# Two attention passes over a sorted edge list: 16 chunks instead of 9 fetched row by row from SyncE

**Trace summary.** How to read it: one execution, slowest core, us unless ns; L and a number is a source line. 1 busy time by engine, 2 the same in 40 slices (tenths; PEclk the granted TensorE clock), 3 DMA queues, 4 the chain that set the end, 5 groups by cost and what they waited for, 6 DMA issues and landing times.

```text
span 7611.8 us, 94392 instructions
## 1 busy us (share of the span) xinstructions
PE 3918.4 (51%) x22163; PEld 3625.7 (48%) x22163; DVE 3705.6 (49%) x9532; ACT 2934.2 (39%) x5708; POOL 4413.3 (58%) x4683
## 2 busy tenths in 40 slices
PE   4544444444445444444444444454666666666666
PEld 3443443443334343343434343443666666666666
DVE  3333333333334443333333333343777777777777
ACT  2222222222223243333333333343555555555555
POOL 5665655655556465555555555554666666666663
PEclk6556556556655555555555555555555555555555
DMA  5222222222222122222222222221222222222221
GB/s 124 62 50 50 50 51 50 50 50 50 50 49 54 39 53 49 47 50 50 46 50 48 49 50 47 50 53 51 77 74 77 74 74 77 74 74 77 74 74 52
DMA packets 334163, 447.03 MB, mean 59 GB/s; under 512 B 143370, under 2 KB 235602, under 8 KB 333372
## 3 DMA queue, kind: packets, MB, share of 16 engines
q0 software_dynamic: 149536, 217.14, 14.6%
q10 hardware_dynamic: 25824, 132.87, 5.6%
q1 hardware_dynamic: 158588, 94.96, 4.9%
HBM read 408.54 MB, written 40.09 MB: 59 GB/s over the span
## 4 chain that ended last, share of the span: by engine, by line
issue 31%; SPq 31%; DVE 20%; another core or an unknown queue 12%; PE 2%; ACT 2%; DVEq 0%; DMA 0%; ACTq 0%; POOLq 0%
SPq L1079 15%; SPq L1075 5%; DVE most L1449 4%; SPq L1048 3%; DVE psum L1444 3%; SPq L1063 2%; SPq L1043 2%; DVE psum L1764 2%; DVE psum L1774 2%; DVE prob L1710 2%; DVE near L1758 2%; SPq L1032 1%; SPq L1116 1%; DVE low L1699 1%
## 5 line engine op out<-in xcount | busy, mean ns | idle before, releaser
L1193 POOL DMA_INDIRECT rows<-tab,idx_now x4623 | 4364.1, 944 | 3108.8 <-issue 1358.3
L2318 PE MATMUL psum<-share,rows 128*65 128x76 f32 (+10 forms) x6204 | 1183.2, 378 | 58.4 <-issue 57.2
L1444 DVE TENSOR_TENSOR_SCAN psum<-cut,psum 48x224 f32<-48x224 bf16 (+3 forms) x524 | 450.2, 882 | 1524.8 <-remote 501.3
L2445 PE MATMUL psum<-own,hot_t 112*128 112x64 f32 x3126 | 691.8, 419 | 855.7 <-DVE mix L1716 759.0
L2318 PEld LDWEIGHTS psum<-share,rows 128*65 128x65 f32 x6204 | 1077.5, 221 | 79.7 <-issue 72.6
L2445 PEld LDWEIGHTS psum<-own,hot_t 112*128 112x128 f32 x3126 | 669.8, 328 | 881.4 <-issue 646.2
L2299 PE MATMUL psum<-ident,most 48*128 48x48 f32 (+1 forms) x524 | 171.9, 426 | 1462.2 <-issue 1040.4
L2299 PEld LDWEIGHTS psum<-ident,most 48*128 48x128 f32 (+1 forms) x524 | 129.9, 307 | 1507.3 <-issue 1069.4
L1962 ACT ACTIVATE psum<-logit 128x48 f32<-128x48 f32 (+1 forms) x262 | 56.0, 214 | 1814.7 <-DVE logit L1474 1472.4
L2461 PE MATMUL psum<-hot,prob 128*128 128x112 f32 x3120 | 666.2, 408 | 4.6 <-DVE prob L1710 4.6
L2461 PEld LDWEIGHTS psum<-hot,prob 128*128 128x128 f32 x3120 | 646.6, 318 | 4.8 <-DVE prob L1710 4.8
(11 more groups left out here) (284 smaller groups left out, 6174.6 us busy)
## 6 DMA issues: line engine op xcount, KB each, us to landing
rel_t<-rel_row ACTq DMA_DIRECT2D x128, 672.0 KB
rows<-tab,idx_now POOLq DMA_INDIRECT x4623
rel_t<-rel_runs ACTq DMA_DIRECT2D x64, 672.0 KB
side_room<-tab SPq DMA_DIRECT2D x2304, 0.3 KB
own<-tab SPq DMA_DIRECT2D x262, 63.0 KB
cut<-cut_row SPq DMA_DIRECT2D x130, 120.2 KB
tab<-row SPq DMA_DIRECT2D x130, 112.0 KB
tab<-row SPq DMA_DIRECT2D x130, 63.0 KB
```

The lines of the kernel that those rows point to most:

```text
L1193: nc.gpsimd.indirect_dma_start(rows_of[p][:, G * c.s + j, 0:D] if raw else rows_of[p][:, G * c.s + j, :], None, x if raw else halves[p], b ...
L1444: done = nc.vector.tensor_tensor_scan(running, cuts[:, 0:-1], values, NEG, ALU.add, ALU.max)
L2318: done = nc.tensor.matmul(summed[:, :, LO[j]:HI[j]], chunk_rows(c, j)[:, 0:D + 1], of[:, j, :, 0:SUBS[j]], start=not opened, stop=j == chu ...
L2445: done = nc.tensor.matmul(added3[:, j, :], hot_t[k][:, P * j:P * j + P], own3[c.s][:, 0:D], start=True, stop=True)
```

**Old kernel.**

| what | value |
|---|---|
| time, median of 3 runs | 7602.82 us (7594.73 to 7610.74) |
| the profiled execution | 7613.76 us, span 7611.8 us |
| busy, PE | 3918.4 us (51%) |
| busy, DVE | 3705.6 us (49%) |
| busy, ACT | 2934.2 us (39%) |
| busy, POOL | 4413.3 us (58%) |
| chain that ended last | issue 31%, SPq 31%, DVE 20%, another core or an unknown queue 12% |
| gathers, L1193 | x4623, 944 ns mean |
| side rows, L1079 | x2304, 0.3 KB each |
| granted TensorE clock, mean | 0.584 |

**Computes.**

```python
def _gat(x, src, dst, W, att_src, att_dst, bias, n):
    xw = (x @ W).reshape(n, H, D)
    a_src = jnp.einsum('nhc,hc->nh', xw, att_src)
    a_dst = jnp.einsum('nhc,hc->nh', xw, att_dst)
    logits = jax.nn.leaky_relu(a_src[src] + a_dst[dst], NEG_SLOPE)
    m = jax.ops.segment_max(logits, dst, num_segments=n)
    ex = jnp.exp(logits - m[dst])
    s = jax.ops.segment_sum(ex, dst, num_segments=n)
    alpha = ex / (s[dst] + EPS)
    msg = xw[src] * alpha[..., None]
    out = jax.ops.segment_sum(msg, dst, num_segments=n)
    return out.mean(axis=1) + bias

...
    h = jax.nn.relu(_gat(x, src, dst, W1, ...) + (x @ lW1 + lb1))
    out = _gat(h, src, dst, W2, ...) + (h @ lW2 + lb2)
...
    x = _layernorm(x + gat_layer(x))        # passes 0 and 1
    x = _layernorm(x + edge_softmax(x))     # pass 2
```

**Change tried.** Sixteen chunks, twelve of unit 117 and four of unit 118, are fetched row by row in each of passes 0 and 1, 21 or 22 rows in each of units 6 to 101, where before it was nine chunks of unit 123 in units 6 to 113. Units 114 to 119, formerly the last turn of every engine's loop over units, are written out. The code is made general in the pass (for pass 2 the number of side chunks is 0, so its branches add nothing).

```diff
-    SIDE, SIDES, SIDE_W = NU - 8, 9, 71
-    SIDE_LOOPS = 2
-    SIDE_TURNS = (NU - RING) // RING // SIDE_LOOPS - (1 if SIDE_LOOPS == 2 else 0)
-    SIDE_STEP = SIDES * P // (SIDE_LOOPS * SIDE_TURNS)
+    SIDE = NU - 14
+    SIDES, SIDE_W = (16, 16, 0), (71, 71, 131)
+    SIDE_LOOPS, SIDE_TURNS = (4, 4, 1), (4, 4, 0)
+    LOOPED = (NU - RING) // RING - 2
...
-            with eng.Fori(1, (NU - RING) // RING) as q:
+            with eng.Fori(1, 1 + LOOPED) as q:
                 for s in range(RING):
                     yield Unit(q, s)
-            for u in range((NU - RING) // RING * RING, end):
+            for u in range(RING * (1 + LOOPED), end):
                 yield Unit(u // RING, u % RING)
...
             def fetch_side_rows(p, c, h):
 
-                if SIDE_STEP == P:
-                    k, r0 = c.q - 1, 0
-                else:
-                    k, r0 = c.q - 1 - SIDE_TURNS * h, SIDE_STEP * h
-                t0, t1 = [SIDE_STEP * (c.s + i) // RING for i in range(2)]
-                at = SIDE_STEP * (c.q - 1 - SIDE_TURNS * h)
-                _, nodes = nc.values_load_multi_w_load_instructions(side_src[h:h + 1, bass.ds(at + t0, t1 - t0)],
+                block, each = P // SIDE_LOOPS[p], SIDES[p] // SIDE_TURNS[p]
+                turn = c.q - 1 - SIDE_TURNS[p] * h
+                t0, t1 = [each * block * (c.s + i) // RING for i in range(2)]
+                at = each * block * turn
+                _, nodes = nc.values_load_multi_w_load_instructions(side_home[p][h:h + 1, bass.ds(at + t0, t1 - t0)],
                                                                     engines=(mybir.EngineType.SP,))
                 for t, node in zip(range(t0, t1), nodes):
-                    r = r0 + t
-                    sp.dma_start(side_rows[r:r + 1, bass.ds(k, 1), 0:SIDE_W].rearrange("p a w -> p (a w)"),
-                                 tab[p][bass.ds(node, 1), HALF:HALF + SIDE_W]).then_inc(side_in[p], 16)
+                    r = block * h + t % block
+                    row = side_rows[p][r:r + 1, bass.ds(each * turn + t // block, 1), 0:SIDE_W[p]].rearrange("p a w -> p (a w)")
+                    at_w = HALF if p < 2 else 4 * D - SIDE_W[p]
+                    sp.dma_start(row, tab[p][bass.ds(node, 1), at_w:at_w + SIDE_W[p]]).then_inc(side_in[p], 16)
 
-            def units_aside():
+            def units_aside(p):
...
-                for h in range(SIDE_LOOPS):
-                    with sp.Fori(1 + SIDE_TURNS * h, 1 + SIDE_TURNS * (h + 1)) as q:
+                for h in range(SIDE_LOOPS[p]):
+                    with sp.Fori(1 + SIDE_TURNS[p] * h, 1 + SIDE_TURNS[p] * (h + 1)) as q:
                         for s in range(RING):
                             yield Unit(q, s), h
-                for u in range(RING * (1 + SIDE_TURNS * SIDE_LOOPS), NU):
+                if SIDE_TURNS[p] * SIDE_LOOPS[p] < LOOPED:
+                    with sp.Fori(1 + SIDE_TURNS[p] * SIDE_LOOPS[p], 1 + LOOPED) as q:
+                        for s in range(RING):
+                            yield Unit(q, s), None
+                for u in range(RING * (1 + LOOPED), NU):
                     yield unit(u), None
...
-                    for j in range(beside(c) if p < 2 else 0, chunks(c)):
+                    for j in range(beside(p, c), chunks(c)):
                         if p < 2 and j == G - 1 and not c.below(RING):
                             pool.wait_ge(sums_ready, n - RING + 2)
```

More of the change, by code:

```diff
@@ L112, in build @@
     assert 4 * ZEROED == P + LATE * W and ZEROED <= P
-    SIDE, SIDES, SIDE_W = NU - 8, 9, 71
-    SIDE_LOOPS = 2
-    SIDE_TURNS = (NU - RING) // RING // SIDE_LOOPS - (1 if SIDE_LOOPS == 2 else 0)
-    SIDE_STEP = SIDES * P // (SIDE_LOOPS * SIDE_TURNS)
-    assert SIDE_LOOPS * SIDE_TURNS * SIDE_STEP == SIDES * P and P % SIDE_STEP == 0 and GW <= SIDE_W <= HALF
-    assert SIDES <= 2 * G and SIDE_TURNS * SIDE_STEP <= G * D
+    SIDE = NU - 14
+    SIDES, SIDE_W = (16, 16, 0), (71, 71, 131)
+    SIDE_LOOPS, SIDE_TURNS = (4, 4, 1), (4, 4, 0)
+    SIDE_ROOM = max(n * (HALF if p < 2 else 131) for p, n in enumerate(SIDES))
+    LOOPED = (NU - RING) // RING - 2
+    assert RING * (1 + LOOPED) <= SIDE - 2 and all(a * b <= LOOPED for a, b in zip(SIDE_LOOPS, SIDE_TURNS))
+    assert all(n <= 2 * G and (n == 0 or n % b == 0 and n * P // a <= G * D) for n, a, b in zip(SIDES, SIDE_LOOPS, SIDE_TURNS))
+    assert SIDES[2] <= G - 2
     SPREADS = [0, RING, 36, 68, 100, NU]
@@ L131, in came_aside @@
     def came_aside(p, c, count):
-        return sum(count(min(SIDES - G * i, G)) for before in range(2) for i in range(-(-SIDES // G))
+        return sum(count(min(SIDES[before] - G * i, G), 2 if before == 2 else 1)
+                   for before in range(3) for i in range(-(-SIDES[before] // G))
                    if (SIDE + i) % RING == c.s and (before < p or before == p and c.at_least(SIDE + i)))
     def first_landed(p, c):
-        return landed(p, c, 1, 1, 2, 2) - 16 * came_aside(p, c, lambda m: 1)
+        return landed(p, c, 1, 1, 2, 2) - 16 * came_aside(p, c, lambda m, first: first)
     def rest_landed(p, c):
-        return landed(p, c, G - 1, LASTC - 1, G - 2, LASTC - 2) - 16 * came_aside(p, c, lambda m: m - 1)
+        return landed(p, c, G - 1, LASTC - 1, G - 2, LASTC - 2) - 16 * came_aside(p, c, lambda m, first: m - first)
     def chunks(c):
@@ L277, in build @@
         row_out = [sb_over_x(f"row_out{k}", [W, D]) for k in range(2)]
-        side_room = sb_over_x("side_room", [P, SIDES * HALF])
-        sb_over_x("rest_of_x", [P, 1520 - SIDES * HALF])
+        side_room = sb_over_x("side_room", [P, SIDE_ROOM])
+        sb_over_x("rest_of_x", [P, 1520 - SIDE_ROOM])
         rows = sb_over_x("rows", [P, RING * G * 2 * D])
@@ L436, in build @@
         rel_out = sem("rel_out")
-        cut_out = sem("cut_out")
+        cut_aside2_in = sem("cut_aside2_in")
         cut_spread = sem("cut_spread")
@@ L542, in build, with beside, chunk_rows @@
         rows_of = (rows_g, rows_g, rows_e)
[L545 to L555, removed]
+        side_rows = [side_room[:, 0:SIDES[p] * w].rearrange("p (c w) -> p c w", w=w) if SIDES[p] else None
+                     for p, w in ((0, HALF), (1, HALF), (2, 131))]
+        side_home = [t[0:SIDE_LOOPS[p]].rearrange(order).bitcast(I32)[:, 0:SIDES[p] * P // SIDE_LOOPS[p]] if SIDES[p] else None
+                     for p, t, order in ((0, logit3[:, :, :], "p c d -> p (c d)"), (1, logit3[:, :, :], "p c d -> p (c d)"),
+                                         (2, share[:, :, :, :], "p c h w -> p (c h w)"))]
+        side_in, side_before = (src0_aside0_in, src_aside1_in, cut_aside2_in), (16, 48, 64)
+        def beside(p, c):
+            return min(max(SIDES[p] - G * (c.u - SIDE), 0), G) if c.at_least(SIDE) else 0
+        def chunk_rows(p, c, j):
+            if j < beside(p, c):
+                return side_rows[p][:, G * (c.u - SIDE) + j, :]
             return rows_g[:, G * c.s + j, :]
@@ L958, in _ @@
             sp.wait_ge(cleared, 5)
-            sp.dma_start(cut_row[0:HALO].rearrange("(p e) -> p e", p=1), pad_b[0:1, 0:HALO]).then_inc(cut_out, 16)
+            sp.dma_start(cut_row[0:HALO].rearrange("(p e) -> p e", p=1), pad_b[0:1, 0:HALO]).then_inc(cut_aside2_in, 16)
             sp.dma_start(cut_row[HALO + EP:HALO + EP + 64].rearrange("(p e) -> p e", p=1), pad_b[0:1, 0:64])\
-                .then_inc(cut_out, 16)
+                .then_inc(cut_aside2_in, 16)
             sp.wait_ge(prep_step, 9)
@@ L994, in _ @@
             sp.wait_ge(rel_made, 4)
-            sp.dma_start(cut_row[HALO:HALO + P * UE].rearrange("(p e) -> p e", p=P), cut_b[:, :]).then_inc(cut_out, 16)
+            sp.dma_start(cut_row[HALO:HALO + P * UE].rearrange("(p e) -> p e", p=P), cut_b[:, :]).then_inc(cut_aside2_in, 16)
             sp.dma_start(cut_row[HALO + P * UE:HALO + EP].rearrange("(p e) -> p e", p=LASTC), cutt_b[:, :])\
-                .then_inc(cut_out, 16)
+                .then_inc(cut_aside2_in, 16)
             def spread_cuts(i):
@@ L1008, in _ @@
             store_x(3)
-            sp.wait_ge(cut_out, 64)
+            sp.wait_ge(cut_aside2_in, 64)
             spread_cuts(0)
@@ L1065, in store, with fetch_side_sources @@
                     sp.dma_start(out[bass.ds(at, W), :], row_out[k][:, :]).then_inc(row_stored, 32)
-            def fetch_side_rows(p, c, h):
-                if SIDE_STEP == P:
-                    k, r0 = c.q - 1, 0
-                else:
-                    k, r0 = c.q - 1 - SIDE_TURNS * h, SIDE_STEP * h
-                t0, t1 = [SIDE_STEP * (c.s + i) // RING for i in range(2)]
-                at = SIDE_STEP * (c.q - 1 - SIDE_TURNS * h)
-                _, nodes = nc.values_load_multi_w_load_instructions(side_src[h:h + 1, bass.ds(at + t0, t1 - t0)],
+            def fetch_side_sources(p):
+                block, n = P // SIDE_LOOPS[p], SIDES[p]
+                to = side_home[p].rearrange("h (k e) -> h k e", e=block)
+                if p < 2:
```

(73 more changed lines are left out.)

**Effect.** Run time went up by 18.4%.

The changed kernel takes 8995.67 us (median of 8 runs, 8985.37 to 9006.62) against 7600.23 us for the kernel before (8 runs, 7590.37 to 7610.74). The ratio is 1.1836, 95% interval 1.1823 to 1.1849: slower by 1395 us. The profiled execution has a span of 8978.8 us.

What follows compares the result with a forecast made beforehand. SyncE was taken to bound the attention passes: +980 and +1640 us for rows, less at most 115 and 17 us, gave near 10,090 us, or 9430 with the cheaper row in both; a point between, 9650 us, range 8700 to 10200.

Steps and rivals of the forecast that it cites:

- SyncE sets the pace in the attention passes: Attention passes: the loop period follows SyncE's own work, 19.1 us a unit in pass 0 and 20.5 us in pass 1.
- The saved gathers are worth little, since GpSimd waits: Attention passes: 14 chunks fewer on GpSimd save some 17 us, largely time in which it waits today.
- Writing out units 114 to 119 moves no work: Last units of the loop, now written out: claimed to move no work; no time was put on it.
- The cost of the added rows: SyncE, 10.67 more rows a unit over 96 units: +980 us in pass 0, +1640 us in pass 1.
- Part of pass 1's cost is stretch that doesn't double: Pass 1: a row may cost 0.96 us as in pass 0, which puts the end near 9430 us.
- both sums: Whole kernel: near 10,090 us if all terms hold, near 9430 us with 0.96 us a row in both passes.
- The twelve units a pass that lose their rows: Both attention passes: units without side rows run at GpSimd's pace of at least 15 us, giving back at most 115 us.
- The register loads: SyncE before a burst: loading eleven indices took up to 3.17 us, 0.29 us a row.
- The rival: SyncE's row issue only looks saturated; rows are absorbed and saved gathers give 7585 us; chance of faster 0.07.

**Why the prediction held in its direction and missed in its size.**

The main cause of the measured outcome is the doubling of the rows that SyncE issues in each unit, 10.67 before and 21.33 after on average. With SyncE's rows taken out and all else as changed, the kernel took 7291.59 us where the kernel before took 7738.91 on the same chip (ratio 0.9422); with nine chunks in the new code it was even with the kernel before (1.0006); with sixteen the ratio is 1.1836. VectorE's scans wait for the boundaries that SyncE fetches behind its burst: 883.2 us of such waits in a stretch of 1600 us of pass 0, where it was 377.5 us before.

- **SyncE sets the pace in the attention passes: right, but one of its arguments was weak.** The chain of waits bears it out, 31% SPq before, 38% after and 0% without side rows. That only 19.8 us of SyncE's waiting was recorded in 1600 us does not: without side rows only 64 us was recorded in 1200, though SyncE stood 5.8 us in each unit of pass 0, and 4.3 us in pass 1, until the row that it stores was finished. With side rows these stands are gone (0.04 us or less), and that does show that SyncE had no slack left.
- **The saved gathers are worth little, since GpSimd waits: right.** With GpSimd gathering the side chunks as well, the ratio was 1.1842 against 1.1836.
- **Writing out units 114 to 119 moves no work: right.** Nine chunks in that code gave 1.0006 (0.9993 to 1.0020).
- **The cost of the added rows, +980 us in pass 0 and +1640 us in pass 1: too high, and this is the term that was mis-sized.** It took 0.96 us for a row in pass 0 and 1.6 us in pass 1, register load included. The unit grew from 19.1 to 25.1 us in pass 0 and from 20.7 to 29.5 us in pass 1, 0.57 and 0.83 us for an added row, and the two terms measured +582 and +850 us. The mean unit with rows, split by what SyncE does in it (us, before and after), shows two different reasons:

| | pass 0 | pass 1 |
|---|---|---|
| burst, first row to last | 7.2, 15.5 | 12.1, 19.9 |
| register load of the row numbers | 1.6, 3.5 | 1.9, 3.5 |
| everything else of the unit | 10.3, 6.1 | 6.7, 6.1 |

In pass 0 the price of a row was right: burst and load grew by 10.3 us, and the prediction had 0.96 x 10.67 = 10.2. What it put at nothing is that SyncE's other instructions take less time when GpSimd is not gathering; they shrank by 4.2 us. In pass 1 the price itself was wrong: burst and load grew by 9.5 us and not by 17. The row spacing was read where GpSimd gathered during most of the burst; a longer unit has the same 15 us of gathers, more of the burst falls outside them, and rows go out 0.5 us apart there and 1.6 us apart during the gathers. With half the gathers left out, the changed kernel fell from a ratio of 1.1836 to 0.9885 with the same rows issued; some 1100 of these 1500 us came back in the units with rows. That the gathers set SyncE's speed is thus shown; that they account for the whole 4.2 us of pass 0 is read from single units and not tested alone.
- **Part of pass 1's cost is stretch that doesn't double: right, but applied too timidly.** It was allowed for in pass 1 alone, where 0.96 us a row gave 9430 us. The point, 9650 us, came out 654 us too high, and the rise was forecast as 2050 us and measured as 1395. That the time lies in the range of 8700 to 10,200 owes something to its width, as both sums, 9430 and 10,090 us, lie well above it.
- **The twelve units a pass that lose their rows, at most 115 us back: too hopeful.** They ran at about 18 us and not at the 15 us of the gathers alone, and gave back 45 us.
- **The register loads, 0.29 us a row: too high.** They grew by 1.95 us a unit in pass 0 and 1.66 in pass 1 for 10.67 more rows, and 21 or 22 in one instruction took 4.43 us (median) after, some 0.2 us each. The Trainium skill, "Runtime: NRT & Kernel Launch", section "Instruction fetch mechanics", states about 200 ns for each register loaded; the trace agrees with its 0.2 us.
- **The rival, that the rows are absorbed in a period that something else sets,** holds for part of the first rows only. The nine chunks raise the unit from about 18 us to 19.3 us in pass 0 and to 21.0 in pass 1, 0.12 and 0.28 us a row, far below the price of the rows that the change adds: they took up the 5.8 and 4.3 us for which SyncE had stood.

The Trainium skill, "Perfetto Trace Analysis", section "What "DMA-bound" means", names the sequencer that issues the DMAs as a limit of its own, apart from the DMA engines. The trace agrees: the 16 DMA engines were busy 18% and 16% of the time in the loops of passes 0 and 1, while 22% of the chain was SyncE's issue of rows.

**What to carry to other kernels.**

Moving work to an engine is free only up to its slack, and the recorded total of waits doesn't measure slack: look at how long the engine stands in front of each of its waits, and try it with the work taken away. The row-by-row fetch paid nothing back here (32 gathers of 1.25 us saved, no difference seen), and the added rows cost 1395 us, since they delayed the one small fetch that VectorE needed each unit. Before more is put on an engine that is already on the chain, take what is there away once: nine chunks had already cost 447 us of 7739. And a spacing that is read while another engine slows this one is a price of that moment: read it with the other engine idle as well (0.5 us here), and ask what the rest of the period will do, since the whole of it stretches and shrinks. Only the change of the whole period gives the price (0.57 and 0.83 us).

**What the hardware showed that was not expected.**

SyncE's instructions slow down while GpSimd gathers. Row issues were about 0.5 us apart with GpSimd idle; during its gathers they were on average 0.9 us apart in pass 0 and 1.6 us in pass 1. The way from the fetch of the boundaries to the own fetch, the same instructions, took 9.85 us in a unit that GpSimd filled with gathers and 2.57 us in one where it stood. With GpSimd idle, VectorE's being busy changed nothing (0.46 us median either way). Halving the gathers took more than 6 us off a unit of pass 1 with the same work on SyncE. Whether it is the issuing or the traffic of the gathers was not separated, nor why it is worse in pass 1.
